# Reordered stage ends, and value rows stored from ScalarE's queue and reloaded behind the store

## The diff under test

In the self-attention stage, the last row tile is normalised ahead of the scatter of the group before; `place` has two buffers, so that its writer waits for one scatter fewer; and the block ends without a drain of GpSimd. In the expert stage, ScalarE issues each value store itself, behind its copy; the sync queue loads value rows first and other data behind them; first weights are loaded ahead of codes, and block 1's key weights are split on VectorE. In the last block the output projections, weight splits and row outputs stand earlier, and VectorE makes the last low part and the last sums instead of GpSimd and ScalarE.

```diff
-        place = sb("r_place", [P, 2, SUP], U32)
+        place = [sb(f"r_place{b}", [P, 2, SUP], U32) for b in range(2)]
...
-        block = ctx.enter_context(nc.Block())
+        block = ctx.enter_context(nc.Block(no_gpsimd_drain=True))
...
                 row(s, 2)
-                if s:
+                if 0 < s < LAST:
                     scatter(s - 1)
                 row(s, 3)
+                if s == LAST:
+                    scatter(s - 1)
...
-                due(dve, s_put, 16 * 2 * SUP * m)
+                due(dve, s_put, 16 * 2 * SUP * (m - 1))
...
-    for m in (KQ, QQ, VQ):
+    for m in (QQ, VQ):
         place(split_at, (1, m))
+    START = ((0, KQ), (0, QQ), (0, VQ), (1, KQ))
...
-            def store_v(n, t):
-                wait_free(sp, chunk_at[n - 1, ("v", t)])
-                sp.dma_start(v_d[...], vs[t][:]).then_inc(s_v_out[t], 16)
...
             load_w(e[0], 0, KQ)
+            load_w(e[0], 0, QQ)
             load_bias_qk(e[0], 0)
+            load_w(e[0], 0, VQ)
             load_codes(at[0], 0)
-            load_w(e[0], 0, QQ)
             load_set(e[0], at[0], 0)
-            load_w(e[0], 0, VQ)
...
-                if n <= LAST:
-                    store_v(n, 0)
+                load_v(s, 1)
                 if s + 3 <= LAST:
                     load_w(e[s + 3], s + 3, KQ)
                 if s + 2 <= LAST:
                     load_codes(at[s + 2], s + 2)
-                load_v(s, 1)
-                if n <= LAST:
-                    load_w(e[n], n, OQ)
-                    store_v(n, 1)
-                if s + 3 <= LAST:
-                    load_w(e[s + 3], s + 3, QQ)
                 if n <= LAST:
                     load_v(n, 0)
+                    load_w(e[n], n, OQ)
                 if s + 3 <= LAST:
                     load_rows(at[s + 3], s + 3)
+                    load_w(e[s + 3], s + 3, QQ)
...
             def values(n, t):
...
                 nc.scalar.activation(vs[t][:], bank_k[bank][:], ACT.Copy).then_inc(s_k_free[bank], 1)
+                act.wait_ge(s_k_free[bank], u + 1)
+                act.dma_start(v_d[...], vs[t][:]).then_inc(s_v_out[t], 16)
...
                 scores(s, 1)
+                if not going:
+                    half("o", 0, 0)
+                    half("o", 0, 1)
...
                 half("v", 1, 0)
+                if not going:
+                    half("o", 1, 0)
...
-            result(LAST, 0)
-            result(LAST, 1)
...
+            dve.wait_ge(s_o_hi, MTILES)
+            nc.vector.tensor_tensor(oth[1][:], ot[:], oth[0][:].bitcast(F32), ALU.subtract).then_inc(s_o_split, 1)
             for j in range(TB):
                 add_bias(LAST, j)
+            for j in range(TB):
...
+                nc.vector.scalar_tensor_tensor(out=y[j][:], in0=bank_k[bank][:], scalar=wt[LAST % 2][:, j:j + 1],
+                                               in1=x[j][:], op0=ALU.mult, op1=ALU.add).then_inc(s_last, 1)
```

More of the change, by code:

```diff
@@ L1232, in scatter @@
                     for k in range(2):
-                        nc.gpsimd.indirect_dma_start(comp_d, bass.IndirectOffsetOnAxis(ap=place[:, k, t:t + 1], axis=0),
+                        nc.gpsimd.indirect_dma_start(comp_d, bass.IndirectOffsetOnAxis(ap=place[s % 2][:, k, t:t + 1], axis=0),
                                                      rows[s % 2][:, t, :], None).then_inc(s_put, 16)
@@ L1705, in route_places @@
                 step(nc.vector.tensor_reduce(place_f[:, 1, :], last_pos[:].rearrange("p e t -> p t e"), X, ALU.max))
-                due(dve, s_put, 16 * 2 * SUP * m)
+                due(dve, s_put, 16 * 2 * SUP * (m - 1))
                 for k in range(2):
-                    nc.vector.tensor_copy(place[:, k, :], place_f[:, k, :]).then_inc(s_place, 1)
+                    nc.vector.tensor_copy(place[m % 2][:, k, :], place_f[:, k, :]).then_inc(s_place, 1)
             def body(s):
@@ L2000, in moe_phase @@
         s_y = sem("e_s_y")
+        s_last = sem("e_s_last")
         s_y_out = [sem(f"e_s_y_out{b}") for b in range(2)]
@@ L2023, in load_w @@
             def load_w(e, n, m):
-                if n == 1 and m != OQ:
-                    sp.wait_ge(s_w0_split, 2 * (KQ, QQ, VQ).index(m) + 2)
-                elif n > 1 or m == OQ and n == 1:
+                if (n - 1, m) in START:
+                    sp.wait_ge(s_w0_split, 2 * START.index((n - 1, m)) + 2)
+                elif n > 0:
                     sp.wait_ge(s_w_split, 2 * split_at[n - 1, m] + 2)
@@ L2062, in load_bias_qk @@
                 sp.dma_start(bias_qk[n % 2][:], bias_d[e][:, 0:2, :]).then_inc(s_bqk_in[n % 2], 16)
-            def store_v(n, t):
-                wait_free(sp, chunk_at[n - 1, ("v", t)])
-                sp.dma_start(v_d[n * NB + HALO + t * P:n * NB + HALO + (t + 1) * P], vs[t][:]).then_inc(s_v_out[t], 16)
             def load_v(s, j):
@@ L2106, in _ @@
             load_w(e[1], 1, QQ)
-            store_v(0, 0)
-            store_v(0, 1)
             load_w(e[1], 1, VQ)
@@ L2202, in _ @@
                         w_lo(s + 2, KQ, k)
+                if s == LAST:
+                    rows_out(s - 1, 0)
                 w_lo(s, OQ, 0)
@@ L2205, in _ @@
                 w_lo(s, OQ, 1)
+                if 0 < s < LAST:
+                    rows_out(s - 1, 0)
                 if s > 0:
-                    rows_out(s - 1, 0)
                     rows_out(s - 1, 1)
@@ L2218, in _ @@
                         w_lo(s + 2, VQ, k)
-            output_lo(MTILES - 1)
-            rows_out(LAST, 0)
-            rows_out(LAST, 1)
+            for j in range(TB):
+                pool.wait_ge(s_last, j + 1)
+                nc.gpsimd.indirect_dma_start(out_d, bass.IndirectOffsetOnAxis(ap=put[LAST % 2][:, j:j + 1], axis=0),
+                                             y[j][:], None, bounds_check=TOK - 1, oob_is_err=False)\
+                    .then_inc(s_y_out[j], 16)
         @block.tensor
@@ L2225, in weights @@
             def weights(n, m, k):
-                if n == 0 and m != OQ:
-                    pe.wait_ge(s_w0_split, 2 * (KQ, QQ, VQ).index(m) + k + 1)
+                if (n, m) in START:
+                    pe.wait_ge(s_w0_split, 2 * START.index((n, m)) + k + 1)
                 else:
@@ L2392, in _ @@
                     turn_codes(n)
-                half("o", 0, 0)
-                half("o", 0, 1)
+                    half("o", 0, 0)
+                    half("o", 0, 1)
                 turn(s, 1, 0)
@@ L2405, in _ @@
                     scores(n, 0)
+                else:
+                    half("o", 1, 1)
                 if s + 2 <= LAST:
@@ L2410, in _ @@
                     turn_rows(s + 2, 1)
-                half("o", 1, 0)
+                if going:
+                    half("o", 1, 0)
                 turn_sums(s, 1)
-                half("o", 1, 1)
+                if going:
+                    half("o", 1, 1)
             for part in range(2):
@@ L2418, in _, with w0_hi @@
         def _(act):
-            def w0_hi(m, k):
+            def w0_hi(n, m, k):
                 if k == 0:
-                    act.wait_ge(s_w_in[m], 16)
+                    act.wait_ge(s_w_in[m], 16 * n + 16)
+                if n == 1:
+                    wait_done(act, chunk_at[-1, ("k", k)])
                 part = part_of(m, k)
@@ L2482, in values @@
                 nc.scalar.activation(vs[t][:], bank_k[bank][:], ACT.Copy).then_inc(s_k_free[bank], 1)
+                act.wait_ge(s_k_free[bank], u + 1)
+                act.dma_start(v_d[n * NB + HALO + t * P:n * NB + HALO + (t + 1) * P], vs[t][:]).then_inc(s_v_out[t], 16)
             def rows_hi(n, i):
@@ L2511, in _ @@
             rows_hi(0, 0)
-            w0_hi(KQ, 0)
+            w0_hi(0, KQ, 0)
             rows_hi(0, 1)
-            w0_hi(KQ, 1)
-            w0_hi(QQ, 0)
+            w0_hi(0, KQ, 1)
+            w0_hi(0, QQ, 0)
+            w0_hi(0, QQ, 1)
             keys(0, 0)
-            w0_hi(QQ, 1)
+            w0_hi(0, VQ, 0)
             keys(0, 1)
-            w0_hi(VQ, 0)
-            w0_hi(VQ, 1)
+            w0_hi(0, VQ, 1)
             queries(0, 0)
@@ L2523, in _ @@
             for k in range(2):
-                w_hi(1, KQ, k)
+                w0_hi(1, KQ, k)
             values(0, 0)
@@ L2532, in _ @@
                 exp(0, r)
-            for k in range(2):
-                w_hi(1, VQ, k)
             for s in range(BLOCKS):
@@ L2551, in _ @@
                     keys(n, 1)
+                if s == 0:
+                    for k in range(2):
+                        w_hi(1, VQ, k)
                 if more:
@@ L2558, in _ @@
                     queries(n, 0)
+                else:
+                    w_hi(s, OQ, 0)
                 exp(s * TB + 1, 2)
+                if not going:
+                    w_hi(s, OQ, 1)
                 exp(s * TB + 1, 3)
@@ L2565, in _ @@
                     result(s - 1, 1)
+                if not going:
+                    output_hi(s, 0)
                 turned(s, 1, 0)
```

(36 more changed lines are left out.)

## What the kernel has to compute

```python
x = x + xattn(layernorm(x), ctx_512, ...)
x = x + attn(layernorm(x), ...)
# experts, on layernorm(x), here called h
probs = softmax(h @ router_w + router_b); _, top2 = top_k(probs, 2)
for e in range(4):
    member = (top2 == e).any(-1)
    order = argsort(~member, stable)          # members first, per sequence
    xg = take(h, order)
    q, k, v = xg @ wq[e] + bq[e], xg @ wk[e] + bk[e], xg @ wv[e] + bv[e]
    y = softmax(mask(q k^T * 0.5)) v @ wo[e] + bo[e]
    out[order] += w_tok * y
x = x + out
```

## Baseline

| what | value |
|---|---|
| median of 3 runs | 3383.9 us (3379.66 to 3383.9) |
| the profiled execution's own time | 3375.54 us |
| its span in the profile | 3373.8 us |
| TensorE (PE) busy | 3087.4 us, 92% |
| VectorE (DVE), ScalarE (ACT), GpSimd (POOL) busy | 57%, 48%, 48% |
| PE busy in 2300 to 3100 us, in the expert blocks | 778.8 of 800 us |
| PE busy in 3315 to 3374 us, at the very end | 37.35 of 59 us |
| first instruction of the expert stage | 2014.31 us |

### Its profile

One profiled execution on the slowest core, in us unless ns is written; L12 is line 12 of the kernel. 1 busy time (PEld: TensorE's weight loads), 2 busy tenths in 40 slices (PEclk: granted clock), 3 DMA queues, 4 the chain that ended last, 5 costly groups with the idle time before them and its releaser, 6 DMA issues. The chain is left out here.

```text
span 3373.8 us, 102907 instructions
## 1 busy us (share of the span) xinstructions
PE 3087.4 (92%) x40987; PEld 2518.9 (75%) x40987; DVE 1917.4 (57%) x3868; ACT 1607.5 (48%) x3285; POOL 1603.7 (48%) x1238
## 2 busy tenths in 40 slices
PE   7709999999999999589999948999999999999997
PEld 6507777777777777467787737888888888888886
DVE  6104554454454454356666545766676767666765
ACT  3204445444544554232222216666666666666663
POOL 1002222222222222245655445677777777777775
PEclk9859999999999999799999969999999999999998
DMA  4492211211211211212222226665666666666652
GB/s 162 162 400 64 66 58 54 64 57 57 62 56 58 61 56 58 80 45 81 76 72 86 78 93 232 203 208 197 221 210 200 207 228 204 212 203 222 207 196 64
DMA packets 279580, 448.64 MB, mean 133 GB/s; under 512 B 94979, under 2 KB 160644, under 8 KB 260614
## 3 DMA queue, kind: packets, MB, share of 16 engines
q1 hardware_dynamic: 240070, 341.59, 31.3%
q10 hardware_dynamic: 22912, 51.72, 4.0%
q0 software_dynamic: 16320, 51.40, 3.9%
HBM read 328.52 MB, written 119.22 MB: 133 GB/s over the span
## 5 line engine op out<-in xcount | busy, mean ns | idle before, releaser
L2165 POOL TENSOR_TENSOR e_w<-e_raw,e_w 128x1024 fp32r<-128x1024 f32 x274 | 654.0, 2405 | 281.0 <-ACT e_w L2437 279.4
L2247 PE MATMUL e_bank_k<-e_xt,e_w 128*128 128x256 f32 x3360 | 468.4, 289 | 3.2 <-DVE e_xt L2646 1.9
L2247 PEld LDWEIGHTS e_bank_k<-e_xt,e_w 128*128 128x128 f32 x3360 | 422.2, 190 | 18.0 <-ACT e_y L2445 6.6
L630 PE MATMUL c_bank_k<-c_wv,c_cth 128*128 128x512 f32 x1536 | 414.2, 411 | 0.0
L630 PE MATMUL c_bank_k<-c_cth,c_wk 128*128 128x512 f32 x1536 | 413.3, 410 | 0.8 <-DVE c_vend L923 0.8
L791 ACT ACTIVATE c_probs<-c_bank_s,c_negmax 128x257 f32<-128x257 f32 x512 | 236.8, 473 | 332.7 <-DVE c_negmax L877 240.4
L871 DVE COPY c_v<-c_bank_k 128x512 f32<-128x512 f32 x256 | 177.0, 692 | 290.8 <-PE c_bank_k L630 288.8
L630 PEld LDWEIGHTS c_bank_k<-c_cth,c_wk 128*128 128x128 f32 x1536 | 270.0, 189 | 81.0 <-issue 26.3
L630 PEld LDWEIGHTS c_bank_k<-c_wv,c_cth 128*128 128x128 f32 x1536 | 269.6, 188 | 81.0 <-issue 26.0
L580 POOL TENSOR_TENSOR c_tail<-c_vl,c_probs 128x128 f32<-128x128 f32 x128 | 52.2, 408 | 551.2 <-ACT c_probs L791 551.2
L2494 ACT ACTIVATE e_ex<-e_ex 128x512 f32<-128x512 f32 x280 | 176.4, 631 | 275.5 <-DVE e_ex L2655 275.4
(11 more groups left out here) (251 smaller groups left out, 5785.8 us busy)
## 6 DMA issues: line engine op xcount, KB each, us to landing
e_raw<-w SPq DMA_DIRECT2D x140, 1024.0 KB, 5.7
rows_scratch<-c_pad ACTq DMA_DIRECT2D x4, 9520.0 KB, 33.0
e_vw<-values_scratch SPq DMA_DIRECT2D x140, 256.0 KB, 3.2
c_ct<-ctx_t SPq DMA_DIRECT2D x128, 256.0 KB, 3.1
e_xr<-rows_scratch SPq DMA_DIRECT2D x35, 512.0 KB, 7.6
values_scratch<-e_vs SPq DMA_DIRECT2D x70, 256.0 KB, 5.5
e_bo<-bias_o SPq DMA_DIRECT2D x35, 256.0 KB, 8.4
n_x<-x SPq DMA_DIRECT2D x8, 1024.0 KB, 5.5
```

What stands on the lines that cost most here:

```text
L630: last = nc.tensor.matmul(bank_k[k][:], lhs, rhs, start=(c == 0 and q == 0), stop=(c == CC - 1 and q == 2))
L2165: nc.gpsimd.tensor_tensor(w[m][1][part], raw[m][part], w[m][0][part].bitcast(F32), ALU.subtract).then_inc(s_w_split, 1)
L2247: last = nc.tensor.matmul(bank_k[bank][:, part * NB:(part + 1) * NB], w[m][a][:, c, g * P:(g + 1) * P], xt[d][:, c, :], start=(c == 0 and ...
```

## A guess before measuring

Three things were taken to set the end in turn: GpSimd's order ending self-attention, TensorE's waits for value rows in expert blocks, and GpSimd's last output work. 10.9 + 1 + 18 + 6 = 36 us, so about 3348 us, range 3329 to 3366.

## On the chip

New time over old: 0.9863, so faster.

The changed kernel takes 3337.46 us (median of 4 runs, 3334.51 to 3338.99), against 3383.9 us for the kernel before. The ratio is 0.9863, with a 95% interval of 0.9846 to 0.988: it is faster by 46.4 us. The two profiled executions lie closer together, with spans of 3373.8 and 3336.8 us, 37.0 us apart; the profiled execution of before, 3375.54 us, was faster than its timed runs (3379.66 to 3386.2 us).

What follows compares the result with a forecast made beforehand.

Steps and rivals of the forecast that it cites:

- The scatter ahead of the last row normalisation costs 10.9 us: End of self-attention: with the last row ahead of group 6's scatter, the last scatter starts near 1985; removes 10.9 us whole.
- The drain is worth 1 us: End of self-attention: leaving out GpSimd's drain adds 1 us of gain, a guess.
- The reload wins 18 us over the blocks, start included: Expert blocks: value rows reloaded directly behind their store land well before use; 18 us for 34 blocks.
- The start, counted in those 18 us: Start of the expert stage: its gain is included in the 18 us for 34 blocks, with no size of its own.
- ScalarE's idle time absorbs the stores: Expert blocks: ScalarE's idle time around the value copies speaks against its 70 stores slowing the kernel.
- The way to a slower time: ScalarE's queue: 70 stores hold it 0.74 us each, 52 us reaches TensorE, only 17 us won: 3419 us; slower 0.03.
- The displaced weight loads have slack: Expert blocks, sync queue: weight loads displaced by the earlier reload of value rows have slack; no size given.
- The last block wins 6 us: Very end: last low half and last sums on VectorE, plus earlier projections, counted together as 6 us.
- The term for VectorE's end: Very end: low half of the last output on VectorE gives some 2.8 us; last scaling and sum there, 1.3 us.
- The 2 us for the earlier pieces: Last block: the earlier projections may give 2 us more.

## Review

### Why the prediction was near, and where its terms were off

The kernel became 46.4 us faster (3383.9 to 3337.46 us, 95% interval of the ratio 0.9846 to 0.988); the forecast was 36 us, 3348 us. The main cause is that in the expert blocks the sync engine's queue now loads value rows again directly after their store, and no longer behind weight and code loads: in one block of the traces the two reloads were issued 5.9 and 11.2 us after their stores before, and 2.0 and 3.1 us in the changed kernel. With the old order of loads alone put back the kernel took 3357.6 us, 20 us more, and TensorE's waits for value rows, none in the changed kernel and 23.2 us before, came back at 25.8 us. Second is the end of self-attention, with 10.3 us by the order of GpSimd's work and 5.3 us by the left-out drain.

The forecast was a sum of terms. Below, the blocks are the stretch from the first to the last of ScalarE's copies of value rows, and the last block is the stretch from there to the end.

- *The scatter ahead of the last row normalisation costs 10.9 us.* Right: 10.3 us. With the old order put back alone, the distance from the third row normalisation to the last scatter went from 16.65 to 26.93 us and the kernel took 3349.34 us.
- *The drain is worth 1 us.* Mis-sized: it is 5.3 us. With the drain put back alone, the distance from the last scatter DMA to the first instruction of the experts went from 4.01 to 9.34 us, and the kernel took 3344.33 us. The forecast called this a guess. The trace of before held the bound: GpSimd was idle for 8.39 us between its last scatter DMA and its first instruction of the experts.
- *The reload wins 18 us over the blocks, start included.* The mechanism was right, but the blocks won 23.6 us: the order of loads gave 18.4 us by itself, the start came on top, and some 1 us has no account. Not all loads ahead of the reload waited for other engines, as the forecast had it: a weight load did, for 10.1 us in that block, but eight loads for the codes cost the 4.7 us in which they were issued.
- *The start, counted in those 18 us.* Mis-sized: it gave 4.0 us more. From the first copy of values to the first sums of the experts it went from 25.2 us (2043.5 to 2068.7) to 21.2 us (2029.7 to 2050.9), and with the old order of loads in the blocks it stayed at 21.3 us. In the chain of before, 8.67 us of a weight load stood there (block 1's value weights), with ScalarE's copies for TensorE queued behind the split of these weights; the change moves that split back. Of the 4.0 us, 1.7 us are idle time of TensorE and 2.3 us its busy time for nearly the same matmuls (19.82 and 17.56 us). The granted clock over the stretch was 0.86 before, where TensorE waited 2.10 and 1.67 us for ScalarE, and 1.00 after, where it waited 1.01 and 0.45 us. This cause is read from the traces and was not run alone.
- *ScalarE's idle time absorbs the stores.* Right, but they brought nothing: with the stores back on the sync queue, directly ahead of the reloads, the kernel took 3335.68 us. The way to a slower time that the forecast priced at 0.74 us for each store did not come about; an issue from ScalarE took 0.33 us.
- *The displaced weight loads have slack.* Right: ScalarE's waits for the weights of its splits (all but the first ones) were 3.9 us before and 4.5 us after, though the loads took 6.7 instead of 5.7 us to land.
- *The last block wins 6 us.* This step failed: it lost 0.4 us. The term for VectorE's end, 4.1 us, was of the right kind; with only that kept the stretch from the last value copy to the end was 52.6 us instead of 55.5, a gain of 2.9 us. The 2 us for the earlier pieces had the wrong sign: they put TensorE (4.97 us) and VectorE (5.93 us) behind GpSimd's gather, which waits for a scatter to land. By the traces they cost 3.3 us beside the new order of loads: with the earlier pieces alone in their old places the kernel took 3332.2 us, though the interval of its ratio (0.9831 to 0.9874) overlaps that of the changed kernel.

In the two traces the changed parts sum to 39.4 us, against 36 forecast: the drain and the start gave more, the last block less. That the sum came so near is in part luck, since these misses offset each other. Up to the third row normalisation of the last group the trace of after took 2.3 us longer, 1971.4 us; kernels with the same code there took 1969.3 to 1972.1 us. The medians lie 46.4 us apart, and not 37.0 us as the two traces: the profiled execution of before was 8.4 us faster than the median of its timed runs, that of after 1.1 us slower. Why stays open.

### What to carry to other kernels

In a queue that serves all loads in one order, put the load that the busiest engine waits for next directly behind what it depends on, and those with a block of slack behind it: the order decided here, and which engine's queue issues the store hardly mattered. At the end of a stage look for work in front of the one piece that everything else hangs on, here eight scatter DMAs ahead of one normalisation. Before work is moved earlier, ask what its input waits for: moved ahead of ready work in an in-order engine it makes that work wait too.

### What the runs showed of the hardware

The drain of GpSimd at the end of a stage held the next stage back by 5.3 us behind eight indirect DMAs (9.34 us with it, twice, and 4.01 us without). A store of 256 KB on one and the same queue took 5.5 us to land where large weight loads were issued beside it, and 2.1 us where they were issued behind the reload; from ScalarE's queue it took 3.2 us with the old order of loads and 2.2 us with the new one. In the last blocks a gather waited for the landing of the scatter before it 2.57 us in the kernel before, and 6.82, 6.56 and 5.59 us in three of the later ones; what makes the difference was not tried. Eight indirect DMAs in a row were issued from GpSimd 1.27 us apart, so that such a scatter held it for 10 us.
